# Four graph layers on one core: projection in mid-tile, addends summed by GpSimd, four mask places, first products in the drains of two to four

## The chip, the cores and the metric

The kernel runs on one core of a Trainium2 chip. The metric is device time in microseconds (us). The engines are PE (TensorE, matrix products; PEld is its weight load), DVE (VectorE), ACT (ScalarE), POOL (GpSimd) and SP (SyncE, which here only issues DMAs). Each engine works off its own instruction queue in order; semaphores tie the queues together.

## What is computed

x is 4096 x 128, adj is a 4096 x 4096 matrix of zeros and ones. Four layers follow each other, each with a residual and a layer norm. The changed stages compute the second half of the first layer, the second layer and the front of the third:

```
# layer 1: U = softmax over the neighbours; feat = (U @ x - ...) shrunk by 1e-6; then
pu = U @ feat
feat_odd2  = feat - coe[3] * pu
feat_even2 = pu + feat_odd2 * rowsum[:, None]
feat_odd2  = coe[0] * feat_odd2 + (1 - coe[0]) * h0
x = layernorm(x + coe[1] * feat_even2 + (1 - coe[1]) * feat_odd2)
# layer 2: a = adj + I, d = rsqrt(a.sum(1))
x = layernorm(x + d[:, None] * (a @ (d[:, None] * (x @ weight))) + bias)
# layer 3: h = layernorm(relu(adj @ (x @ gcn_w) + gcn_b)), then a Mamba block over h
x = layernorm(x + mamba(h))
# layer 4: a distance layer whose weights come from adj
```

## The kernel before

The 4096 rows are 32 tiles of 128 rows (`NT = 32`). **Stage a** loads adj, transposes it into a 0/1 mask of 8 bits (`mT`) and a second mask (`s1T`), writes both to DRAM, and computes the first softmax product. **Stage b** is the second product of layer 1 with its norm, and the projection of the normed rows by `W1`. **Stage c** is the product of layer 2 with its norm, and the projection by `Wg`. **Stage d** is the product of layer 3 with relu and norm; parts of the Mamba block's first chunk are laid between its tiles (`PE_D`, `ACT_D`, `DVE_D`: they name the tile before which a part runs). Then the Mamba block runs.

The order of the work is written out by hand. Every engine has, for every stage, a function `step(it, par, static)` that issues its part of tile `it`; `tiles` (L867) unrolls the first tiles, loops over the others, two a round, and unrolls `lag` further steps in which only the late parts of the last tiles are done. There is no planner. A tile of stage b goes through the engines so:

- SP (`step`, L950): the adj columns to be checked (`entries`, 1 MB), `s1T` and `mT` of the tile (512 KB each, two places each, free when the product two tiles back is done), then the tile's rows of `h0` (64 KB, after `b_x1`).
- PE (L1054): `turn` transposes the normed rows of tile it-2 (L1080); 32 matmuls by `s1T` (L1066); 32 matmuls by `s2T` (L1070); `project` multiplies the transposed rows of tile it-2 by `W1` (L1086). `project` waits for `b_low`, as bank 5 of PSUM is read until then.
- ACT (L1208): copies the transposed rows out (L1205), the first product scaled (`ta`, L1216), the projection's high half (`b_hi`, L1219), and a square root for the norm (L1201).
- DVE (`stepB`, L1469): `masks` makes `s2T` (L1502); `check` counts entries of adj that aren't 0 or 1 (L1457); `tailB` sums the two products (L1482, L1484), adds `feat`, `xs`, `k2` and `h0` in four instructions (L1485, L1486, L1487, L1489), and norms (L1461 to L1466, result `xn`, semaphore `b_x1`); `lowpart` for tile it-3 writes the projection back into `feat` (L1511) and its low half into `y1` (L1512, semaphore `b_low`).
- POOL (L1123): `xs = xn + b1row` (L1127, semaphore `b_cp`).

Stages c and d have one product a tile, by `mT` alone (L1103), so SP loads 512 KB of adj columns and 512 KB of `mT` a tile, `mT` again into two places. PE's order in them is `turn`, product, `project`. DVE's `stepC` (L1517) has `check`, three instructions that add up the addends (L1524, L1525, L1526), the norm and `lowpart`; `stepD` (L1539) has `check`, L1543, L1544, L1545 and the norm. In stage c POOL copies `xn` to `xs` (L1131). A stage's first product waits until the stage before has written its last `y` (`b_hi`, `b_low`, or `c_hi`, `c_low`).

Of the kernel before, what the change touches and what calls it, by code (L numbers as in the profile page):

```python
# [85 lines left out]
def build(nc, A, out):  # L86
    ctx = ExitStack()
    with ctx:
# [94 lines left out]

        cwrow = s1r[:, 0, 0:2 * DI * KC].bitcast(F32)
# [19 lines left out]
            "b_ldS0", "b_ldS1", "b_ldM0", "b_ldM1", "b_h0", "b_h1", "b_s2", "b_chk", "b_adj0", "b_adj1", "b_prod", "b_ta", "b_var", "b_std", "b_x1", "b_xTp", "b_xTe", "b_y", "b_hi", "b_tail", "b_low", "b_cp",  # L204
            "c_ldM0", "c_ldM1", "c_chk", "c_adj0", "c_adj1", "c_prod", "c_ta", "c_var", "c_std", "c_x", "c_xTp", "c_xTe", "c_y", "c_hi", "c_low", "c_cp", 
            "d_ldM0", "d_ldM1", "d_chk", "d_adj0", "d_adj1", "d_prod", "d_ta", "d_var", "d_std", "d_x", "d_xTp", "d_xTe", 
# [660 lines left out]
        def tiles(eng, step, n=NT, lag=0, at={}):  # L867


            start = 4 if lag else 2  # L870
            for it in range(start):
                step(it, it % 2, it)
            for stop in [*sorted(at), n]:
                with eng.Fori(start // 2, stop // 2) as i:
                    step(i * 2, 0, None)
                    step(i * 2 + 1, 1, None)
                if stop in at:
                    at[stop]()
                start = stop
            for it in range(n, n + lag):  # L880
                step(it, it % 2, it)
# [3 lines left out]
        def _(q):  # L885
# [51 lines left out]

            def entries(st, it, par, static):

                if static is None or static >= 2:  # L940
                    q.wait_ge(S[st + "_chk"], it - 1)
                elif st == "b":
                    q.wait_ge(S["a_adjT"], 4 * NT)
                else:
                    q.wait_ge(S["b_chk" if st == "c" else "c_chk"], NT)
# [4 lines left out]
            def step(it, par, static):  # L950
                entries("b", it, par, static)
                if static == 0:
                    q.wait_ge(S["a_prod"], NT)
                    q.wait_ge(S["a_s2"], NT)
                elif static == 1:
                    pass
                else:
                    q.wait_ge(S["b_prod"], it - 1)
# [5 lines left out]
                if static is None or static >= 2:  # L964
                    q.wait_ge(S["b_x1"], it - 1)
# [5 lines left out]
            for st, prev in (("c", "b"), ("d", "c")):  # L971
                def step(it, par, static):
                    entries(st, it, par, static)
                    if static == 0:
                        q.wait_ge(S[prev + "_prod"], NT)
                    elif static != 1:
                        q.wait_ge(S[st + "_prod"], it - 1)
                    passed(q)
                    q.dma_start(mT[:, par, :].bitcast(U8), stM[bass.ds(it, 1)].rearrange("o p n -> (o p) n")).then_inc(S[f"{st}_ldM{par}"], 16)
                tiles(q, step, at=between(SYNC_D, lambda k: mamba_sync(q, 0, k)) if st == "d" else {})  # L980
# [8 lines left out]
        def _(p):  # L989
# [64 lines left out]
            def step(it, par, static):  # L1054
                if static == 0:
                    p.wait_ge(S["a_spl"], NT)
                    p.wait_ge(S["a_low"], NT)
                if static is None or static >= 2:
                    turn("b", it - 2, par)
                if static is None or static < NT:  # L1060
# [4 lines left out]
                    for j in range(NT):  # L1065
                        p.matmul(PS[:, 2 * par, 0:2 * D], s1T[:, par, j * P:(j + 1) * P], y1b[:, j, :], start=(j == 0), stop=(j == NT - 1))  # L1066
                    p.wait_ge(S["b_s2"], it + 1)
# [4 lines left out]
                if static is None or static >= 2:  # L1072
# [14 lines left out]
            tiles(p, step, lag=2)  # L1087


            for st, W, y, prev in (("c", Wg, y1, "b"), ("d", None, y2, "c")):  # L1090
                def step(it, par, static):
# [3 lines left out]
                    if static is None or static >= 2:  # L1095
                        turn(st, it - 2, par)
                    if static is None or static < NT:
                        p.wait_ge(S[f"{st}_ldM{par}"], (it - par) * 8 + 16)
# [3 lines left out]
                        for j in range(NT):  # L1102
                            ins = p.matmul(PS[:, par, 0:2 * D], mT[:, par, j * P:(j + 1) * P], y[:, j, 0:2 * D], start=(j == 0), stop=(j == NT - 1))  # L1103
                        ins.then_inc(S[st + "_prod"], 1)
                    if static is None or static >= 2:
                        project(st, W, it - 2, par)
                tiles(p, step, lag=2, at=between(PE_D, lambda k: mamba_pe(p, 0, k)) if st == "d" else {})
# [6 lines left out]
        def _(g):  # L1114
# [7 lines left out]

            def step(it, par, static):  # L1123
                if static is None or static >= 2:
                    g.wait_ge(S["b_x1"], it - 1)
                    passed(g)
                    g.tensor_tensor(xs[:, bass.ds(it - 2, 1), :].rearrange("p o d -> p (o d)"), xn[:, par, :], b1row[:], ALU.add).then_inc(S["b_cp"], 1)  # L1127
# [12 lines left out]
        def _(s):  # L1140
# [67 lines left out]
            def step(it, par, static):  # L1208
                t = it - 2
                if static is None or static >= 2:  # L1210
                    evac_xT("b", t, par)
# [5 lines left out]
                if static is None or static >= 2:  # L1217
                    s.wait_ge(S["b_y"], t + 1)
                    s.activation(y1[:, bass.ds(t, 1), 0:D].rearrange("p o d -> p (o d)"), PS[:, 5, 0:D], ACT.Copy, scale=dsc[:, bass.ds(t, 1)]).then_inc(S["b_hi"], 1)  # L1219
# [374 lines left out]
```

## Time and profile before

| | us |
|---|---|
| median of 3 runs | 1616.5 (1608.73 to 1619.6) |
| the profiled execution: its time | 1615.28 |
| its span, first to last instruction | 1613.4 |
| busy in the span: PE, DVE, ACT, POOL | 1267.9, 1252.6, 609.7, 409.1 |
| mean granted clock of TensorE | 0.94 of full speed |

The stages lie one behind the other in the span: a to about 400 us, b from 407 to 684, c from 692 to 854, d from 855 to 1045, and the Mamba block and the last layer from 1045 to the end. In the timeline rows the first number is the start in us from the span's start, the second the length in us; `x32` after a row says that so many instructions are merged in it; what stands in square brackets is idle time before it and what ended that. DVE instructions overlap a little at their ends, so what one costs is read from start to start.

### The profile page before, as it was taken

To read this page: it belongs to the slowest core of one execution; us is meant where nothing else is said; L and a number is where in the kernel's file an instruction comes from. 1 tells how busy PE (TensorE), PEld (TensorE's weight loads), DVE (VectorE), ACT (ScalarE), POOL (GpSimd) and SP (SyncE) were. 2 spreads that over 40 slices of the span, in tenths; PEclk is the share of its full clock that TensorE was granted. 3 is DMA by queue.
4 is the path that set the end of the run, shared out by engine and by line. 5 is a ranking of instruction groups with operands and counts; after the bars stand their busy time and mean duration, and the time that the engine had idled before them with its cause. 6 is when DMAs were issued, how large, how long until landed. Compare 5 with 4: busy or idle time off the path is not lost. (4 is left out here: it accounts for less than half of the span.)

```text
span 1613.4 us, 27792 instructions
## 1 busy us (share of the span) xinstructions
PE 1267.9 (79%) x8498; PEld 893.1 (55%) x8498; DVE 1252.6 (78%) x2435; ACT 609.7 (38%) x965; POOL 409.1 (25%) x202
## 2 busy tenths in 40 slices
PE   6289998898888898878887986738887876987554
PEld 4278787787777777767675665513243333333122
DVE  3888878876778888857665455669989989998995
ACT  3744444443111111112221354426724753662332
POOL 0000000000000000010000000067856775785782
PEclk8699999999899999989998999879999998999898
DMA  5379888885676676556656465477867875786792
GB/s 201 110 278 334 302 301 315 313 316 206 238 258 247 245 259 247 213 180 213 212 198 202 141 205 163 157 240 256 285 216 245 274 270 197 258 274 224 259 296 72
DMA packets 97370, 379.94 MB, mean 235 GB/s; under 512 B 12186, under 2 KB 21154, under 8 KB 89122
## 3 DMA queue, kind: packets, MB, share of 16 engines
q1 hardware_dynamic: 93156, 377.24, 67.5%
q10 hardware_dynamic: 4160, 2.10, 0.4%
q8 instruction: 20, 0.33, 0.1%
q14 instruction: 34, 0.28, 0.1%
HBM read 343.09 MB, written 36.21 MB: 235 GB/s over the span
## 5 line engine op out<-in xcount | busy, mean ns | idle before, releaser
L526 POOL TENSOR_TENSOR s2T<-feat,adjt 128x1024 f32<-128x1024 f32 x128 | 381.3, 2980 | 156.5 <-DVE state L559 117.2
L399 PE MATMUL PS<-mT,idf 128*128 128x512 f32 x512 | 254.2, 630 | 125.9 <-DVE mT L562 125.9
L568 DVE TENSOR_TENSOR_SCAN y<-PS,state,s2T 128x1024 f32<-128x1024 f32 x128 | 299.2, 2340 | 28.0 <-POOL s2T L526 15.4
L1103 PE MATMUL PS<-y,mT 128*128 128x256 f16 x2048 | 247.4, 282 | 46.2 <-DMA mT<-scratch_mT 44.1
L1103 PEld LDWEIGHTS PS<-y,mT 128*128 128x128 fp8e4 x2048 | 204.2, 101 | 84.7 <-issue 54.8
L399 PEld LDWEIGHTS PS<-mT,idf 128*128 128x128 f32 x512 | 93.8, 196 | 281.7 <-DVE mT L562 196.3
L476 ACT ACTIVATE PS<-y2b,Aneg 128x1024 f32 (+1 forms) x128 | 141.7, 1115 | 185.9 <-DVE y L568 180.8
L562 DVE TENSOR_TENSOR mT<-y,adjt 128x1024 f32<-128x1024 f32 x128 | 174.2, 1362 | 17.0 <-PE PS L399 17.0
L1040 PE MATMUL PS<-y,s1T 128*128 128x262 f16 x1024 | 135.4, 280 | 52.3 <-DVEq L1393 25.6
L1127 POOL TENSOR_TENSOR xs<-xn,b1row 128x128 f32 (+1 forms) x32 | 14.5, 453 | 632.7 <-issue 389.5
L1457 DVE SCALAR_TENSOR_TENSOR adjt<-adjt 128x1024 f32<-128x1024 f32 (+1 forms) x96 | 151.4, 1577 | 11.4 <-DVE xn L1466 6.3
L1187 ACT ACTIVATE mT<-PS 128x1024 fp8e4<-128x1024 bf16 x128 | 123.8, 1020 | 42.7 <-PE PS L1026 42.4
L1201 ACT ACTIVATE rstd<-mv,sc 128x1 f32<-128x1 f32 x96 | 28.3, 295 | 292.2 <-DVE mv L1463 292.2
L1040 PEld LDWEIGHTS PS<-y,s1T 128*128 128x128 fp8e4 x1024 | 97.6, 100 | 69.6 <-issue 53.9
L1049 PE MATMUL PS<-y,s2T 128*128 128x262 f16 x1024 | 123.5, 277 | 2.7 <-DVE y L1324 2.7
L1066 PE MATMUL PS<-y1b,s1T 128*128 128x256 f16 x1024 | 119.8, 276 | 7.2 <-DVE y2b L1421 7.2
L1070 PE MATMUL PS<-y2b,s2T 128*128 128x256 f16 x1024 | 117.0, 273 | 0.0
L1066 PEld LDWEIGHTS PS<-y1b,s1T 128*128 128x128 fp8e4 x1024 | 100.5, 99 | 20.9 <-issue 7.5
L1049 PEld LDWEIGHTS PS<-y,s2T 128*128 128x128 fp8e4 x1024 | 100.2, 98 | 20.9 <-DVE y L1324 4.0
L1070 PEld LDWEIGHTS PS<-y2b,s2T 128*128 128x128 fp8e4 x1024 | 100.2, 98 | 11.6
L1026 PE MATMUL PS<-idb,adjt 128*128 128x128 bf16 x1024 | 76.1, 225 | 4.8 <-ACT mT L1187 4.8
L1026 PEld LDWEIGHTS PS<-idb,adjt 128*128 128x128 bf16 x1024 | 68.3, 101 | 8.7 <-issue 5.2
(207 smaller groups left out, 1462.0 us busy)
## 6 DMA issues: line engine op xcount, KB each, us to landing
adjt<-scratch_bc SPq DMA_DIRECT2D x256, 512.0 KB, 4.6
adjt<-in_adj_dram SPq DMA_DIRECT2D x32, 2048.0 KB, 8.5
mT<-scratch_mT SPq DMA_DIRECT2D x96, 512.0 KB, 5.0
adjt<-in_adj_dram SPq DMA_DIRECT2D x32, 1024.0 KB, 5.2
adjt<-in_adj_dram SPq DMA_DIRECT2D x64, 512.0 KB, 4.2
scratch_mT<-mT SPq DMA_DIRECT2D x32, 512.0 KB, 7.8
scratch_s1T<-s1T SPq DMA_DIRECT2D x32, 512.0 KB, 6.7
s1T<-scratch_s1T SPq DMA_DIRECT2D x32, 512.0 KB, 6.0
```

The source lines that it names most:

```text
L399: ins = p.matmul(PS[:, sums_at(h) + b, :], idf[:], hC[i % NHC][:, b * BANK:(b + 1) * BANK], start=False, stop=(n == DS - 1))
L476: s.activation(decay(i), half(dt4, a, h), ACT.Exp, scale=Aneg[:, h, n:n + 1]).then_inc(S["m_dA"], 1)
L526: g.tensor_tensor(dBu[:, i % 2, :], half(dtu4, a, h), BC[:, i % NB, 0, :], ALU.mult).then_inc(S["m_dBu"], 1)
L562: v.tensor_tensor(hC[i % NHC], hh[:, i % 4, :], BC[:, i % NB, 1, :], ALU.mult).then_inc(S["m_hC"], 1)
L568: v.tensor_tensor_scan(hh[:, i % 4, :], decay(i), dBu[:, i % 2, :], state[:, i:i + 1], ALU.mult, ALU.add).then_inc(S["m_h"], 1)
L1026: ins = p.transpose(bank[:, k * P:(k + 1) * P], tops[:, par, j * P:(j + 1) * P], idb[:])
L1040: p.matmul(PS[:, 2 * op, 0:2 * COLS], s1T[:, op, j * P:(j + 1) * P], y1[:, j, :], start=(j == 0), stop=(j == NT - 1))
L1049: ins = p.matmul(PS[:, 2 * op + 1, 0:2 * COLS], s2T[:, op, j * P:(j + 1) * P], y2[:, j, :], start=(j == 0), stop=(j == NT - 1))
L1066: p.matmul(PS[:, 2 * par, 0:2 * D], s1T[:, par, j * P:(j + 1) * P], y1b[:, j, :], start=(j == 0), stop=(j == NT - 1))
L1070: ins = p.matmul(PS[:, 2 * par + 1, 0:2 * D], s2T[:, par, j * P:(j + 1) * P], y2b[:, j, :], start=(j == 0), stop=(j == NT - 1))
L1103: ins = p.matmul(PS[:, par, 0:2 * D], mT[:, par, j * P:(j + 1) * P], y[:, j, 0:2 * D], start=(j == 0), stop=(j == NT - 1))
L1457: v.scalar_tensor_tensor(out=a, in0=a, scalar=0.0, in1=a, op0=ALU.is_gt, op1=ALU.not_equal, accum_out=cnt[:, "bcd".index(st), bass.ds(it, ...
```

## The change

In stage b, `project` is moved from the end of tile it, where it served tile it-2, to between the two products of tile it, where it serves tile it-3 (`lag` 3 instead of 2). The addends that don't depend on the product are summed into `xs` ahead of it by POOL: `own` does `xs += feat * k2` in four blocks of eight tiles, and for each tile POOL scales `h0` and adds it. DVE then needs one instruction where it had four. The loads of `h0` wait for POOL (`b_q`) instead of for `b_x1`. The projected rows are added to `xs` rather than written to `feat`, so that stage c needs two instructions of DVE where it had three. In stages c and d the masks have four places (`mT` and `s1T`), loaded up to four tiles ahead, the adj columns being issued two steps later; the PSUM banks are given back by `c_tail` and `d_tail` instead of `c_x` and `d_x`. At the end of stages b and c, `opening` issues 28 of the 32 matmuls (`HEAD`) of the next stage's tiles 0 and 1 ahead of the last transposes and projections; stage b's first product likewise runs 28 matmuls before it waits for the last four rows.

```diff
+        masks4 = [m[:, k, :] for m in (mT, s1T) for k in range(2)]
+        NM = len(masks4)
+        HEAD = NT - 4
...
-        def tiles(eng, step, n=NT, lag=0, at={}):
+        def tiles(eng, step, n=NT, lag=0, at={}, per=2, ended=None):
...
+            if ended is not None:
+                ended()
             for it in range(n, n + lag):
-                step(it, it % 2, it)
+                step(it, it % per, it)
...  SP, stage b: s1T and mT of tiles 0 and 1, and h0
-                if static == 0:
-                    q.wait_ge(S["a_prod"], NT)
-                    q.wait_ge(S["a_s2"], NT)
...
+                    q.wait_ge(S["a_prod"], NT - 1 + static)
+                    q.wait_ge(S["a_s2"], NT - 1 + static)
...
-                    q.wait_ge(S["b_x1"], it - 1)
+                    q.wait_ge(S["b_q"], it - 1)
...  SP, stages c and d
+                        if static is None or static >= NM:
+                            q.wait_ge(S[st + "_prod"], it - (NM - 1))
...
+                        q.dma_start(masks4[par].bitcast(U8), stM[bass.ds(it, 1)].rearrange("o p n -> (o p) n")).then_inc(S[f"{st}_ldM{par}"], 16)
+                    if static is None or static >= 2:
+                        entries(st, it - 2, par % 2, None if static is None else static - 2)
...  PE, stage b
+                        if static in (0, 1) and j == 0:
+                            p.wait_ge(S["a_tail"], NT - 1 + static)
+                        if static == 0 and j in (0, HEAD):
+                            p.wait_ge(S["a_low"], NT if j else HEAD)
                         p.matmul(PS[:, 2 * par, 0:2 * D], s1T[...], y1b[:, j, :], start=(j == 0), stop=(j == NT - 1))
+                if static is None or static >= 3:
+                    project("b", W1, it - 3, 1 - par)
...
-                if static is None or static >= 2:
-                    project("b", W1, it - 2, par)
+            def opening(st, prev, y):
+                def products():
+                    p.wait_ge(S[prev + "_low"], HEAD)
+                    for it in range(2):
+                        p.wait_ge(S[f"{st}_ldM{it}"], 16)
+                        p.wait_ge(S[prev + "_tail"], NT - 1 if prev == "b" else NT - 1 + it)
+                        for j in range(HEAD):
+                            p.matmul(PS[:, it, 0:2 * D], masks4[it][:, j * P:(j + 1) * P], y[:, j, 0:2 * D], start=(j == 0), stop=False)
+                return products
...
-                if st == "d" and t is not None:
-                    p.wait_ge(S["d_xTe"], t)
+                if st != "c":
+                    p.wait_ge(S[st + "_xTe"], t)
...
-                            p.wait_ge(S[st + "_x"], it - 1)
+                            p.wait_ge(S[st + "_tail"], it - 1)
...  POOL, stage b
+            def own(k):
+                r = slice(k * NT // 4, (k + 1) * NT // 4)
+                g.tensor_tensor(feat[:, r, :], feat[:, r, :], k2[...].broadcast_to([P, NT // 4, D]), ALU.mult).then_inc(S["b_own"], 1)
+                g.wait_ge(S["b_own"], 2 * k + 1)
+                g.tensor_tensor(xs[:, r, :], xs[:, r, :], feat[:, r, :], ALU.add).then_inc(S["b_own"], 1)
+            g.wait_ge(S["s_ex"], 3)
+            g.wait_ge(S["a_feat"], NT)
+            own(0)
             def step(it, par, static):
...
+                    g.wait_ge(S[f"b_h{par}"], (it - par) * 8 + 16)
+                    g.tensor_scalar(h0t[:, par, :], h0t[:, par, :], sc[:, 26:27], None, ALU.mult).then_inc(S["b_hs"], 1)
+                    g.wait_ge(S["b_own"], 2 if static is not None and static < 4 else 8)
+                    g.wait_ge(S["b_hs"], it + 1)
+                    g.tensor_tensor(tile(xs, it), tile(xs, it), h0t[:, par, :], ALU.add).then_inc(S["b_q"], 1)
+                if static in (1, 2, 3):
+                    own(static)
...  DVE, before stage b, in tailB, lowpart and stepC
+            ct(v.tensor_tensor(dinv[:], deg[:], dsc[:], ALU.mult))
+            ct(v.tensor_scalar(rsum[:], k2[:], sc[:, 27:28], coe[:, 1:2], ALU.mult, ALU.add))
...
-                ct(v.scalar_tensor_tensor(out=tb[:, D:2 * D], in0=tb[:, 0:D], scalar=sc[:, 27:28], in1=row(feat, t), ...))
-                ct(v.scalar_tensor_tensor(out=tb[:, 0:D], in0=tb[:, 0:D], scalar=coe[:, 1:2], in1=row(xs, t), ...))
-                ct(v.scalar_tensor_tensor(out=tb[:, 0:D], in0=tb[:, D:2 * D], scalar=one(k2), in1=tb[:, 0:D], ...))
-                v.wait_ge(S[f"b_h{par}"], (t - par) * 8 + 16)
-                ct(v.scalar_tensor_tensor(out=tb[:, 0:D], in0=h0t[:, par, :], scalar=sc[:, 26:27], in1=tb[:, 0:D], ...))
+                v.wait_ge(S["b_q"], t + 1)
+                ct(v.scalar_tensor_tensor(out=tb[:, 0:D], in0=tb[:, 0:D], scalar=one(rsum), in1=row(xs, t), ...))
...
-                    v.tensor_scalar(row(keep, t), PS[:, 5, 0:D], sca, None, ALU.mult)
+                    v.wait_ge(S["b_cp"], t + 1)
+                    v.scalar_tensor_tensor(out=row(xs, t), in0=PS[:, 5, 0:D], scalar=dinv[...], in1=row(xs, t), ...)
...
-                    ct(v.tensor_tensor(tb[:, 0:D], ta[:, par, 0:D], row(feat, it), ALU.add))
-                    ct(v.tensor_tensor(tb[:, 0:D], PS[:, par, 0:D], tb[:, 0:D], ALU.add))
-                    ct(v.scalar_tensor_tensor(out=tb[:, 0:D], in0=tb[:, 0:D], scalar=deg[...], in1=row(xs, it), ...))
+                    ct(v.scalar_tensor_tensor(out=tb[:, 0:D], in0=PS[:, par, 0:D], scalar=deg[...], in1=ta[:, par, 0:D], ...))
+                    v.sem_inc(S["c_tail"], 1)
+                    ct(v.tensor_tensor(tb[:, 0:D], tb[:, 0:D], row(xs, it), ALU.add))
```

ACT's part of stage b now copies the projection's high half (of tile it-3) ahead of `ta`; the scale by `deg` in stage c is moved into ACT's copy `ta`.

## Rows read from the trace of the kernel before

**Rows 1.** Busy time by stretch: us, PE, PEld, DVE, ACT, POOL, granted clock, DMA share, GB/s.
```profile
407.00:684.00 277.00, 247.51 (x2139) 212.27 (x2139) 225.52 (x481) 41.34 (x123) 14.04 (x31) 0.99 0.68 245
```

**Rows 2.** Waits from 407 to 684 us: who for whom, us in total, times, longest.
```profile
PE PS L1086 <- DVE y L1512: 28.4, 29, 2.1
```

**Rows 3.** Sum lines of DVE's tails in b, c, d: ns min/median/max, first and last start.
```profile
L1482 DVE SCALAR_TENSOR_TENSOR tails<-PS,g,ta x32: 473/480/482, 418.2 to 683.2; 128x256 f32<-128x256 f32 x32
...
L1524 DVE TENSOR_TENSOR tails<-ta,feat x32: 284/292/370, 698.3 to 847.9; 128x128 f32<-128x128 f32 x32
...
L1543 DVE SCALAR_TENSOR_TENSOR tails<-PS,sc,ta x32: 344/350/352, 859.9 to 1043.6; 128x128 f32<-128x128 f32 x32
```

**Rows 4.** Timeline of stage b, one tile, DVE and PE: start us, length us.
```profile
479.96 3.48 PEld L1070 LDWEIGHTS PS<-y2b,s2T 128*128 128x128 fp8e4 x32
...
480.42 0.35 DVE L1485 SCALAR_TENSOR_TENSOR tails<-tails,sc,feat 128x128 f32<-128x128 f32 x1 [0.17 <-DVE tails L1484]
...
482.28 0.29 DVE L1461 BATCH_NORM_STATS2 bn<-tails 128x6 f32<-128x128 f32 x1
...
484.01 0.35 DVE L1511 TENSOR_SCALAR feat<-PS,dsc 128x128 f32 x1 [0.20 <-DVE xn L1466]
...
484.53 1.22 DVE L1502 TENSOR_TENSOR s2T<-mT,s1T 128x1024 int32<-128x1024 int32 x1
484.67 0.30 PEld L1086 LDWEIGHTS PS<-W,xTt 128*128 128x128 f32 x2 [1.23 <-DVE y L1512]
...
484.89 0.14 PEld L1080 LDWEIGHTS PS<-idf,xn 128*128 128x128 f32 x1
...
485.00 3.48 PEld L1066 LDWEIGHTS PS<-y1b,s1T 128*128 128x128 fp8e4 x32
```

**Rows 5.** DMA issues from 410 to 680 us: size, median us to landing.
```profile
mT<-scratch_mT SPq DMA_DIRECT2D x30, 512.0 KB, 6.8
```

**Rows 6.** POOL's instructions by line: ns min/median/max, first and last start.
```profile
L1127 POOL TENSOR_TENSOR xs<-xn,b1row x32: 443/452/456, 430.1 to 687.4; 128x128 f32 x28, 128x128 f32<-128x128 f32 x4
...
L526 POOL TENSOR_TENSOR s2T<-feat,adjt x128: 2328/3067/3337, 1060.4 to 1581.8; 128x1024 f32<-128x1024 f32 x128
...
L1131 POOL COPY xs<-xn x32: 293/293/1347, 700.9 to 850.7; 128x128 f32 x30, 128x128 f32<-128x128 f32 x2
```

**Rows 7.** Timeline of the Mamba block, DVE and POOL side by side.
```profile
1177.49 3.06 POOL L526 TENSOR_TENSOR s2T<-feat,adjt 128x1024 f32<-128x1024 f32 x1 [3.22 <-DVE state L559]
1178.27 2.34 DVE L568 TENSOR_TENSOR_SCAN y<-PS,state,s2T 128x1024 f32<-128x1024 f32 x1
...
1184.68 2.88 POOL L526 TENSOR_TENSOR s2T<-feat,adjt 128x1024 f32<-128x1024 f32 x1 [0.68 <-DVE state L559]
...
1185.84 2.80 DVE L562 TENSOR_TENSOR mT<-y,adjt 128x1024 f32<-128x1024 f32 x1 [0.43 <-PE PS L399]
```

**Rows 8.** Timeline from 682 to 692 us: the end of stage b.
```profile
689.98 0.50 PEld L1086 LDWEIGHTS PS<-W,xTt 128*128 128x128 f32 x2 [1.35 <-ACT xTt L1205]
...
691.93 9.50 PE L1103 MATMUL PS<-y,mT 128*128 128x256 f16 x64 [1.15 <-DVE y L1512]
```

**Rows 9.** Waits from 692 to 855 us, stage c.
```profile
PE PS L1103 <- DMA mT<-scratch_mT: 25.8, 26, 2.5
```

**Rows 10.** Timeline of stage c, one tile of DVE without a wait.
```profile
813.62 0.29 DVE L1524 TENSOR_TENSOR tails<-ta,feat 128x128 f32<-128x128 f32 x1
...
814.92 0.29 DVE L1461 BATCH_NORM_STATS2 bn<-tails 128x6 f32<-128x128 f32 x1 [0.19 <-DVE tails L1526]
...
818.15 0.29 DVE L1524 TENSOR_TENSOR tails<-ta,feat 128x128 f32<-128x128 f32 x1
```

**Rows 11.** Timeline of stage d: DVE's tiles 8 and 9, the product of tile 26.
```profile
900.90 0.35 DVE L1543 SCALAR_TENSOR_TENSOR tails<-PS,sc,ta 128x128 f32<-128x128 f32 x1 [2.84 <-ACT ta L1251]
...
904.80 0.35 DVE L1543 SCALAR_TENSOR_TENSOR tails<-PS,sc,ta 128x128 f32<-128x128 f32 x1
...
1008.37 6.50 PE L1103 MATMUL PS<-y,mT 128*128 128x256 f16 x32 [2.74 <-DMA mT<-scratch_mT]
```

More of the change, by code:

```diff
@@ L865, in build @@
         block = ctx.enter_context(nc.Block())
-        def tiles(eng, step, n=NT, lag=0, at={}):
-            start = 4 if lag else 2
+        def tiles(eng, step, n=NT, lag=0, at={}, per=2, ended=None):
+            start = 4 if lag or per > 2 else 2
             for it in range(start):
-                step(it, it % 2, it)
+                step(it, it % per, it)
             for stop in [*sorted(at), n]:
-                with eng.Fori(start // 2, stop // 2) as i:
-                    step(i * 2, 0, None)
-                    step(i * 2 + 1, 1, None)
+                full = start + (stop - start) // per * per if start % per == 0 else start
+                if full > start:
+                    with eng.Fori(0, (full - start) // per) as i:
+                        for k in range(per):
+                            step(i * per + (start + k), (start + k) % per, None)
+                for it in range(full, stop):
+                    step(it, it % per, it)
                 if stop in at:
@@ L1086, in project @@
                     p.matmul(PS[:, 5, 0:D], xTt[:, par, :], W[:], start=True, stop=True).then_inc(S[st + "_y"], 1)
-            tiles(p, step, lag=2)
+            tiles(p, step, lag=3, ended=opening("c", "b", y1))
             for st, W, y, prev in (("c", Wg, y1, "b"), ("d", None, y2, "c")):
@@ L1095, in step @@
                     if static is None or static >= 2:
-                        turn(st, it - 2, par)
+                        turn(st, it - 2, par % 2)
                     if static is None or static < NT:
-                        p.wait_ge(S[f"{st}_ldM{par}"], (it - par) * 8 + 16)
+                        p.wait_ge(S[f"{st}_ldM{par}"], (it - par) * (16 // NM) + 16)
                         if static is None or static >= 2:
-                            p.wait_ge(S[st + "_x"], it - 1)
+                            p.wait_ge(S[st + "_tail"], it - 1)
                         passed(p)
-                        for j in range(NT):
-                            ins = p.matmul(PS[:, par, 0:2 * D], mT[:, par, j * P:(j + 1) * P], y[:, j, 0:2 * D], start=(j == 0), stop=(j == NT - 1))
+                        for j in range(HEAD if static in (0, 1) else 0, NT):
+                            ins = p.matmul(PS[:, par % 2, 0:2 * D], masks4[par][:, j * P:(j + 1) * P], y[:, j, 0:2 * D], start=(j == 0), stop=(j == NT - 1))
                         ins.then_inc(S[st + "_prod"], 1)
                     if static is None or static >= 2:
-                        project(st, W, it - 2, par)
-                tiles(p, step, lag=2, at=between(PE_D, lambda k: mamba_pe(p, 0, k)) if st == "d" else {})
+                        project(st, W, it - 2, par % 2)
+                if st == "d":
+                    tiles(p, step, lag=2, per=NM, at=between(PE_D, lambda k: mamba_pe(p, 0, k)))
+                else:
+                    tiles(p, step, lag=2, per=NM, ended=opening("d", "c", y2))
             p.wait_ge(S["d_xTe"], NT)
@@ L1126, in step @@
                     passed(g)
-                    g.tensor_tensor(xs[:, bass.ds(it - 2, 1), :].rearrange("p o d -> p (o d)"), xn[:, par, :], b1row[:], ALU.add).then_inc(S["b_cp"], 1)
+                    g.tensor_tensor(tile(xs, it - 2), xn[:, par, :], b1row[:], ALU.add).then_inc(S["b_cp"], 1)
             tiles(g, step, lag=2)
```

87 lines of the change are left out of this document (44 added, 43 removed).

## The prediction

> **What bounds the kernel now.** I read the busy times by stretch first. In stage b PE is busy 247.5 of 277 us and DVE 225.5, at a granted clock of 0.99 (the 2.4 GHz level nearly throughout) and a DMA share of 0.68 [rows 1]: two engines near full, so the next view is who waits for whom. There PE's `project` waits 28.4 us in 29 waits for DVE's `lowpart` [rows 2], about 1 us a tile. The starts of DVE's sum line give the tile's length: (683.2 - 418.2) / 31 = 8.55 us [rows 3]. The timeline of one tile then shows DVE going from one instruction to the next, and PE idle between its second product and the projection until L1512 is done [rows 4]. So stage b is bound by DVE, 8.55 us a tile. In stage c a tile takes (847.9 - 698.3) / 31 = 4.83 us [rows 3]; a DVE tile without a wait takes 818.15 - 813.62 = 4.53 [rows 10], and PE waits 25.8 us in 26 waits for `mT` [rows 9]: DVE, with the mask loads just behind it. In stage d the first nine intervals average (904.80 - 859.9) / 9 = 4.99 us, though a DVE tile that finds its data ready takes 904.80 - 900.90 = 3.90 [rows 3, 11]: there the mask loads bind. From tile 10 on, the Mamba parts of PE, ACT and DVE set the pace, save where a product is late.
>
> **Stage b.** DVE loses three of four adding instructions. The four take 482.28 - 480.42 = 1.86 us, 0.465 each [rows 4], so 1.40 go. `lowpart`'s two instructions took 484.53 - 484.01 = 0.52 us [rows 4]; the new one reads `xs` as well, and two waits come in (`b_q` in `tailB`, `b_cp` in `lowpart`): +0.2 at most. DVE: 8.55 - 1.40 + 0.20 = 7.35 us a tile. PE: two products of 3.48 us, from `project` to `turn` 0.22, from `turn` to the product 0.11 [rows 4], 7.29 in all; with semaphore and loop work, which I bound at 0 to 0.3, 7.3 to 7.6. `project` in mid-tile serves tile it-3, whose transposed rows ACT copied, and whose predecessor's low half DVE wrote, a tile before; it waits for nothing. `turn` then becomes what is late next: it needs `xn` of tile it-2, which DVE finishes some 2 us ahead at these lengths.
>
> The loads of a tile are issued when the product two tiles back is done, and `mT` lands 6.8 us later behind 1 MB of adj [rows 5], inside a tile of 7.4 or more. `h0` now queues behind the two masks instead of ahead of them, and lands with them; what waits for it is POOL, a tile ahead of DVE. ACT writes the high half ahead of `ta`, which waits for the product anyway: nothing.
>
> POOL gets a scale (as a one-input copy, 0.29 us, or as an add, 0.45) and an add (0.45) a tile, beside the add it has [rows 6]: 1.3 us in a tile, with its own time hidden. What may not be hidden is what it does to DVE. The trace shows it: a DVE product of two SBUF tiles that began at 1185.84, while POOL was at work from 1184.68 to 1187.56, took 2.80 us, and the same amount of work takes 1.22 [rows 7, 4]; a scan with one input in PSUM, begun while POOL was at work, kept to 2.34 [rows 7]. The other way round, POOL's copy of 0.293 us took 1.347 once [rows 6]. So an instruction of DVE with two SBUF inputs (`masks`, `check`, two adds) stands still behind one of POOL. If scale and one add met such an instruction in every tile, DVE would need 7.35 + 2 x 0.45 = 8.25 us. I take 7.7: PE's upper 7.6 and a little; for when DVE is held up it falls behind the DMA landing that starts POOL, and POOL then meets norm and `lowpart`, which have one SBUF input. Gain: 31 x (8.55 - 7.7) = 26 us, between 31 x 0.3 = 9 and 31 x 1.15 = 36 (7.4 a tile).
>
> The Trainium skill says the same of the cause: in "SBUF — State Buffer", section "Who interferes with whom", whichever of GpSimd and a DVE instruction with two SBUF inputs comes first has the shared port pair for its whole length, and the other is blocked fully. By that rule taken for every meeting, b's gain would be the 9 us; by the overlap that I read from the rows it is 26.
>
> **The opening of b.** `own` adds eight POOL instructions of 1024 elements, at least 2.33 us each [rows 6], 18.6 us in the first four tiles, with DVE's instructions between them. In a tile DVE has some 4.2 us with two SBUF inputs and 3.1 without; 4 x 3.1 = 12.4 can pass beside POOL, 6.2 can't. I take +5 (first transposes have slack), bounds 0 and 18.6. The 28 matmuls begun early gain nothing: the second product waits for `masks` of tile 0, which stands behind DVE's work per stage, two small instructions longer now.
>
> **The drains.** From b's last sum to c's first are 698.3 - 683.2 = 15.1 us, from c's to d's 12.0 [rows 3]. After it, b's end is: 56 matmuls of 3.48 / 32, 6.1 us; three projections in a row, each waiting for the low half before, 691.93 - 689.98 = 1.95 each [rows 8], 5.9; four matmuls and ACT's copy, 1.0. That is 13.0 from the last product, 12.3 from the last sum: -2.8. At c's end two projections remain: 6.1 + 3.9 + 1.0 = 11.0, some 10 from the sum: -2. Together -5; bounds 0 (the projections stand behind the 6.1 us) and -8.
>
> **Stage c.** Three instructions took 814.92 - 813.62 = 1.30 [rows 10]; two take 0.87, so DVE needs 4.1 to 4.2. PE: 3.48 + 0.33 [rows 4] and up to 0.3, 3.8 to 4.1. The mask loads, two tiles further ahead, stop counting. I take 4.25: 31 x 0.58 = 18 us; bounds 0 (another load late instead) and 31 x 0.73 = 22.6. The adj loads now stand behind masks in SP's queue, but their places come free two tiles ahead as before.
>
> **Stage d.** Nine intervals from 4.99 to 3.90: 9.8 us. At tile 26 PE waited 2.74 us for `mT`, and the product then took 6.50 us instead of about 3.65, nearly all at the lower clock level, 1.2 GHz, after that idle time [rows 11]; tile 30 is one more like it. Some of this lies beside DVE's Mamba parts: I take 3 us each. Together 16; bounds 0 and 22.
>
> **Sum:** -26 + 5 - 5 - 18 - 16 = -60 against the profiled execution's 1615.28, 1555; the median of the runs is 1.2 higher, so 1556. The Mamba block is not touched.
>
> **Rivals.** (1) POOL meets DVE in every tile: 8.25 us in b, -9, and +10 in the opening; with the rest, -38: 1578. For it: [rows 7]; against: the retreat described. Chance 0.20. (2) In c and d the adj loads take the masks' place as what is late: -60 + 34 = -26, 1590. For it: the order in SP's queue; against: 26 waits for `mT`, none for adj, in [rows 9]'s view. Chance 0.12. (3) POOL never matters and b runs at 7.4: -36 - 8 - 22 - 18 = -84, 1532. Chance 0.14. (4) The projection in mid-tile still waits, b stays at 8.55, the change there doing less than it says: -60 + 26 = -34 with the opening, 1582. Chance 0.05. (5) Slower: each of POOL's three instructions holds DVE up by 1.35 us, the longest copy of [rows 6]. Then b has 7.35 + 4.05 = 11.4 us a tile, +88, the opening +18.6, the rest -39: 1684. It decides from 9.2 us a tile, 0.6 us for each POOL instruction; a POOL add takes 0.45, which speaks against. Chance 0.03.
>
> **Numbers.** My forecast, 1556, has a chance of 0.46; its own range is 1545 to 1570. From 1538 to 1590 the range takes in it, (1), (2) and (4), leaving out most of (3), and (5). A measurement here can tell 1%, 16 us, from nothing: below 1600 faster, 0.93; between, 0.04 (the edges of 2 and 4); slower, 0.03.
>
> **What would show it.** Right: in b, starts of DVE's sum 7.6 to 7.8 apart, no wait of PE for `lowpart`, PE's idle time a wait for `xn` or none; `check` or `masks` stretched in the first four tiles only; in c 4.2 to 4.3 with no wait for masks; in d 3.9 in tiles 0 to 9; 13 us from b's last product to c's first sum. Wrong: DVE's two-input instructions stretched in every tile of b (1); waits for adj in c and d (2); PE waiting in mid-tile (4).

## The result, and the profile after

The changed kernel takes 1557.8 us (median of 4 runs, 1555.32 to 1560.07) against 1613.5 us before (1608.73 to 1619.6, now of 4 runs): a ratio of 0.9652, 95% interval 0.9611 to 0.9694. Timed again later, beside the last three experiments, it took 1555.9 us. The profiled execution took 1556.0 us with a span of 1554.2, against 1613.4 before. The rows below are its answers to those of before. In its kernel L1082 and L1089 are the two products of b, L1113 is `project`, L1107 `turn` and L1130 the product of c and d; on DVE L1551 is `masks`, L1509 `check`, L1534, L1574 and L1593 the sums that open a tail, L1518 writes `xn`, and L1562 is the last instruction of `lowpart`.

Busy time by stretch, for stages b, c and d: us, PE, PEld, DVE, ACT, POOL, granted clock, DMA share, GB/s.

```profile
405.00:655.00 250.00, 238.42 (x2113) 208.20 (x2114) 202.69 (x389) 39.16 (x126) 78.34 (x103) 0.97 0.80 277
667.00:801.00 134.00, 126.12 (x1067) 106.86 (x1065) 95.65 (x281) 37.25 (x123) 10.22 (x31) 0.97 0.74 245
811.00:985.00 174.00, 144.73 (x1047) 110.48 (x1047) 103.84 (x287) 73.97 (x129) 0.00 (x0) 0.94 0.51 176
```

Against [rows 1], PE is busy 95% of stage b instead of 89%, in 27 us less; POOL's 78 us hold time in which it stood still, as will be seen. The sum lines of DVE's tails (ns min/median/max, first and last start) answer to [rows 3]:

```profile
L1534 DVE SCALAR_TENSOR_TENSOR tails<-PS,g,ta x32: 474/480/483, 421.0 to 655.4; 128x256 f32<-128x256 f32 x32
L1574 DVE SCALAR_TENSOR_TENSOR tails<-PS,deg,ta x32: 341/347/351, 667.5 to 800.2; 128x128 f32<-128x128 f32 x32
L1593 DVE SCALAR_TENSOR_TENSOR tails<-PS,sc,ta x32: 345/350/351, 811.0 to 984.2; 128x128 f32<-128x128 f32 x32
```

By their starts, b went from 265.0 to 234.4 us (first to last sum), the drain to c from 15.1 to 12.1, c from 149.6 to 132.8, the drain to d from 12.1 to 10.8, d from 183.7 to 173.2. What follows d is 569.8 us before and 570.0 after.

The waits in b of TensorE and VectorE (455 to 655 us), then of TensorE in c and in d: who for whom, us in total, times, longest.

```profile
PE PS L1107 <- DVE xn L1518: 0.8, 4, 0.3
DVE rstd L1517 <- ACT rstd L1252: 9.8, 27, 0.4
...
DVE s2T L1551 <- issue: 4.4, 13, 0.4
...
PE PS L1113 <- DVE y L1562: 5.6, 14, 0.5
PE PS L1107 <- DVE xn L1518: 2.0, 1, 2.0
...
PE PS L1107 <- ACT f2row L1296: 17.9, 10, 6.5
PE PS L1107 <- DVE xn L1518: 10.2, 6, 3.7
```

The 28.4 us of [rows 2] and the 25.8 us of [rows 9] are gone, and no wait for a mask is left in c or d. The opening of b, DVE and POOL (start us, length us):

```profile
410.27 1.90 POOL L1156 TENSOR_TENSOR feat<-feat,k 128x1024 f32<-128x1024 f32 x1 [370.67 <-DVEq L1501]
410.41 2.83 DVE L1551 TENSOR_TENSOR s2T<-mT,s1T 128x1024 int32<-128x1024 int32 x1 [0.29 <-DVE rsum L1500]
412.24 3.20 POOL L1158 TENSOR_TENSOR xs<-xs,feat 128x1024 f32<-128x1024 f32 x1
413.17 4.43 DVE L1509 SCALAR_TENSOR_TENSOR adjt<-adjt 128x2048 f32<-128x2048 f32 x1
415.44 3.71 POOL L1168 TENSOR_SCALAR tails<-tails,sc 128x128 f32<-128x128 f32 x1
...
417.52 1.21 DVE L1551 TENSOR_TENSOR s2T<-mT,s1T 128x1024 int32<-128x1024 int32 x1
418.66 2.37 DVE L1509 SCALAR_TENSOR_TENSOR adjt<-adjt 128x2048 f32<-128x2048 f32 x1
```

POOL's piece begins 0.14 us ahead of the mask operation, which then takes 2.83 us instead of 1.22; the check takes 4.43 instead of 2.28. But POOL's scale of 0.6 us takes 3.71: released at 415.44, it stands behind the check, and the next mask, back to back with that check, goes ahead of it and keeps its 1.21. In a steady tile the pieces lie beside DVE's norm:

```profile
506.41 2.28 DVE L1509 SCALAR_TENSOR_TENSOR adjt<-adjt 128x2048 f32<-128x2048 f32 x1
507.87 0.39 PE L1113 MATMUL PS<-W,xTt 128*128 128x128 f32 x2
508.10 3.66 PE L1089 MATMUL PS<-y2b,s2T 128*128 128x256 f16 x32
508.62 0.48 DVE L1534 SCALAR_TENSOR_TENSOR tails<-PS,g,ta 128x256 f32<-128x256 f32 x1
510.36 0.60 POOL L1168 TENSOR_SCALAR tails<-tails,sc 128x128 f32<-128x128 f32 x1 [5.61 <-DMA tails<-in_L_gnn_h_dram]
511.23 0.41 POOL L1172 TENSOR_TENSOR xs<-xs,tails 128x128 f32 x1 [0.27 <-POOL tails L1168]
511.43 0.35 DVE L1518 TENSOR_SCALAR xn<-tails,mv,rstd 128x128 f32<-128x128 f32 x1
511.84 0.33 PE L1107 MATMUL PS<-idf,xn 128*128 128x128 f32 x1
512.00 3.66 PE L1082 MATMUL PS<-y1b,s1T 128*128 128x256 f16 x32
512.04 0.45 POOL L1178 TENSOR_TENSOR xs<-xn,b1row 128x128 f32 x1 [0.40 <-DVE xn L1518]
515.96 0.48 DVE L1534 SCALAR_TENSOR_TENSOR tails<-PS,g,ta 128x256 f32<-128x256 f32 x1
```

DVE's sum comes again after 515.96 - 508.62 = 7.34 us. From tail 4 to tail 30 such intervals alternate between 7.35 and 7.6 or so, with a mean of 7.53 us (8.65 before, counted the same way). The longer one holds DVE's wait named "issue" in the rows of waits, about 0.34 us before the mask of every second tile; the loop makes two tiles a round.

### The profile page after: what moved, and what is told of

It reads as the page before. It is cut to its first block and busy times, and to the rows that moved or that the text cites. A ratio compares the mean times of both kernels' runs of the same rounds, so it can differ in the third digit from the quotient of the medians.

```text
span 1554.2 us, 27807 instructions
## 1 busy us (share of the span) xinstructions
PE 1260.5 (81%) x8498; PEld 890.9 (57%) x8498; DVE 1219.4 (78%) x2309; ACT 608.9 (39%) x965; POOL 469.8 (30%) x274
## 5 line engine op out<-in xcount | busy, mean ns | idle before, releaser
L573 DVE TENSOR_TENSOR_SCAN y<-PS,state,s2T 128x1024 f32<-128x1024 f32 x128 | 299.0, 2339 | 27.8 <-POOL s2T L531 15.1
L1509 DVE SCALAR_TENSOR_TENSOR adjt<-adjt 128x1024 f32<-128x1024 f32 (+1 forms) x96 | 154.1, 1605 | 11.6 <-DVE xn L1518 6.6
L1054 PEld LDWEIGHTS PS<-y,s1T 128*128 128x128 fp8e4 x1024 | 97.6, 100 | 69.5 <-issue 53.7
L1130 PE MATMUL PS<-y,s1T 128*128 128x256 f16 x1024 | 127.2, 287 | 0.0
L1089 PE MATMUL PS<-y2b,s2T 128*128 128x256 f16 x1024 | 119.9, 277 | 6.0 <-DVE s2T L1551 6.0
L1082 PE MATMUL PS<-y1b,s1T 128*128 128x256 f16 x1024 | 117.6, 273 | 4.1 <-DVE y2b L1471 4.1
L1156 POOL TENSOR_TENSOR feat<-feat,k 128x1024 f32<-128x1024 f32 x4 | 7.7, 1918 | 370.7 <-DVEq L1501 370.7
L1130 PEld LDWEIGHTS PS<-y,s1T 128*128 128x128 fp8e4 x1024 | 105.5, 103 | 16.7 <-issue 0.3
L1089 PEld LDWEIGHTS PS<-y2b,s2T 128*128 128x128 fp8e4 x1024 | 101.7, 99 | 19.0 <-issue 6.4
L1082 PEld LDWEIGHTS PS<-y1b,s1T 128*128 128x128 fp8e4 x1024 | 99.2, 98 | 16.4 <-DVE y2b L1471 4.4
L1130 PE MATMUL PS<-y,mT 128*128 128x256 f16 x912 | 105.3, 274 | 2.2 <-DVE y L1562 2.2
L1130 PEld LDWEIGHTS PS<-y,mT 128*128 128x128 fp8e4 x912 | 88.7, 98 | 13.5 <-issue 2.8
```

Of the source, the lines that this page charges most:

```text
L573: v.tensor_tensor_scan(hh[:, i % 4, :], decay(i), dBu[:, i % 2, :], state[:, i:i + 1], ALU.mult, ALU.add).then_inc(S["m_h"], 1)
L1054: p.matmul(PS[:, 2 * op, 0:2 * COLS], s1T[:, op, j * P:(j + 1) * P], y1[:, j, :], start=(j == 0), stop=(j == NT - 1))
L1089: ins = p.matmul(PS[:, 2 * par + 1, 0:2 * D], s2T[:, par, j * P:(j + 1) * P], y2b[:, j, :], start=(j == 0), stop=(j == NT - 1))
L1130: ins = p.matmul(PS[:, par % 2, 0:2 * D], masks4[par][:, j * P:(j + 1) * P], y[:, j, 0:2 * D], start=(j == 0), stop=(j == NT - 1))
L1509: v.scalar_tensor_tensor(out=a, in0=a, scalar=0.0, in1=a, op0=ALU.is_gt, op1=ALU.not_equal, accum_out=cnt[:, "bcd".index(st), bass.ds(it, ...
```

## The experiments

The theory was the prediction's: b gains because VectorE loses additions, c and d because the masks come early, the drains because of the moved products. The main rival was that the place of the projection on TensorE's queue makes b's gain.

**The projection back at the tile's end.**

```diff
-                if static is None or static >= 3:
-                    project("b", W1, it - 3, 1 - par)
...
+                if static is None or static >= 2:
+                    project("b", W1, it - 2, par)
```

> The changed kernel with one part undone: in stage b the projection stands behind the second product again, for the tile two back, and ScalarE's high part behind its eviction. The changed kernel takes 1557.8 us and 7.50 us a tile in steady b (1555.32 to 1560.07). Theory A, VectorE and the products together set the tile and the place of the projection matters little once VectorE's tail is short: the wait of the projection for the low part, 0.9 us a tile before, shrinks with the tail, 0 to 0.3 us a tile, so 1557 to 1567 us. Rival B, the mid-tile place is what bought stage b's gain: the whole 0.9 us comes back on TensorE's queue, 8.4 us a tile, 28 x 0.9 = 25 us, so 1580 to 1586 us.

It took 1554.9 us (ratio to before 0.9628, 0.9599 to 0.9657), and the tile 7.50 us. The projection's new place gives nothing here; the drain from b to c is even 0.9 us shorter without it (11.2 us).

**The additions back on VectorE.**

```diff
-                v.wait_ge(S["b_q"], t + 1)
-                ct(v.scalar_tensor_tensor(out=tb[:, 0:D], in0=tb[:, 0:D], scalar=one(rsum), in1=row(xs, t), op0=ALU.mult, op1=ALU.add))
+                ct(v.scalar_tensor_tensor(out=tb[:, D:2 * D], in0=tb[:, 0:D], scalar=sc[:, 27:28], in1=row(feat, t), op0=ALU.mult, op1=ALU.add))
...
+                ct(v.scalar_tensor_tensor(out=tb[:, 0:D], in0=h0t[:, par, :], scalar=sc[:, 26:27], in1=tb[:, 0:D], op0=ALU.mult, op1=ALU.add))
```

> The changed kernel with VectorE doing the four additions of stage b's tail again (the learned feature, the input, k2 and h0), and GpSimd with only its add of the bias; the mid-tile projection, the four mask places and the moved products stay. Theory A, the additions were VectorE's floor in b: three instructions of 0.3 to 0.4 us more per tile, that is 7.5 + 1.2 = 8.6 to 8.7 us a tile, + 32 to 36 us over 28 tiles, less what GpSimd's four large pieces cost in b's opening (tail 4 moved from 453.2 to 455.6 us by them, in spite of an earlier start): 1580 to 1592 us, tail 4 near 447 to 450 us. Rival B, TensorE's queue was the bound and the projection's new place freed it: 7.6 to 7.8 us a tile, 1557 to 1567 us.

It took 1589.4 us (0.9834, 0.9807 to 0.9861). A tile takes 8.94 us, more than the 8.65 of before, though the projection stands in mid-tile. TensorE's waits in b (460 to 690 us) show why:

```profile
PE PS L1107 <- DVE xn L1504: 33.1, 24, 1.9
```

The wait of [rows 2] has only changed its place: now `turn` waits for `xn`. With the long tail on VectorE the mid-tile place does not help either, and with the short one both places give 7.5 us: b's gain is the additions'. Why a tile takes 0.29 us more than before wasn't separated.

**The masks asked for late.**

```diff
                         if static is None or static >= 2:
+                            entries(st, it, par % 2, static)
+                            q.wait_ge(S[st + "_prod"], it - 1)
-                        if static is None or static >= NM:
-                            q.wait_ge(S[st + "_prod"], it - (NM - 1))
```

> The changed kernel with the mask loads of stages c and d asked for as late as before: SP first asks for the check's columns of a tile, then for its mask after the product two tiles back, though four places are there; the first two masks of each stage and the moved products stay. Theory A, the mask's landing ended TensorE's waits of c only because the load was late; without the early loads c goes back towards 4.8 us a tile, 4.27 + 0.4 to 0.55, 28 x 0.5 = + 14 us, and d's tiles 0 to 9 from 4.25 to 4.6 to 5.0, + 4 to + 7: 1572 to 1580 us. Rival B, c and d gained from VectorE's shorter tail alone: the wait for the mask stays under VectorE's 4.27 us, 1556 to 1561 us.

It took 1590.5 us (0.9851, 0.9813 to 0.9889): the early loads are worth 33 us, where theory A had 14 to 22: 22.6 us more in c and 12.7 in d, first to last sum. TensorE's waits for masks are back, here in c from 667 to 801 us:

```profile
PE PS L1130 <- DMA s1T<-scratch_mT: 10.3, 8, 2.3
PE PS L1130 <- DMA mT<-scratch_mT: 10.1, 9, 2.3
```

And one product behind such a wait, in the timeline, with its granted clock (third column from the end) by stretch:

```profile
704.36 5.32 PE L1130 MATMUL PS<-y,mT 128*128 128x256 f16 x32 [2.34 <-DMA mT<-scratch_mT]
```

```profile
704.40:709.50 5.10, 5.10 (x32) 3.94 (x33) 1.72 (x4) 0.00 (x0) 0.29 (x1) 0.67 0.73 237
```

The wait costs twice: after 2.34 us without work the product has a mean clock of 0.67, some of it at the 1.2 GHz level, and takes 5.32 us instead of 3.66. First to last sum, c takes 155.4 us, more than the 149.6 of before, with VectorE's tail shorter. The excess lies in the first eight intervals (44.2 us against 36.9), three of them of 7.4 to 8.2 us; what makes these worse than before wasn't separated.

**The moved products taken back.**

```diff
-            tiles(p, step, lag=3, ended=opening("c", "b", y1))
+            tiles(p, step, lag=3)
...
-                        for j in range(HEAD if static in (0, 1) else 0, NT):
+                        for j in range(NT):
```

> The changed kernel without the 2 x 28 products moved into the drains before c and d; the first two tiles of c and d do all 32 blocks again. In the changed kernel the time from the last tail of b to the first of c is 12.08 us against 15.05 before, from c to d 10.75 against 12.07. Theory A, the moved products are what shortened the drains, and as the first two masks still come early, half to all of the 4.3 us comes back: 1559.5 to 1563 us, both drains longer. Rival B, the drains are held by the last tails, projections and low parts, and the early mask loads alone gave the gain: 1557 to 1559 us.

It took 1558.4 us (0.9638, 0.961 to 0.9666): no difference that can be measured. The drains do get longer, 14.6 and 12.9 us instead of 12.1 and 10.8; so theory A's mechanism is there, and without the moved products the drains are about those of before (15.1 and 12.1). But the time comes back behind them: sum 1 to sum 2 of c takes 3.56 us without the moved products and 5.73 with them (d: 4.12 and 5.52). From the changed kernel's timeline, start of c:

```profile
666.00 1.87 PE L1130 MATMUL PS<-y,mT 128*128 128x256 f16 x8 [1.29 <-DVE y L1562]
669.86 0.47 PE L1107 MATMUL PS<-idf,xn 128*128 128x128 f32 x1 [2.00 <-DVE xn L1518]
670.13 6.16 PE L1130 MATMUL PS<-y,s1T 128*128 128x256 f16 x32
```

```profile
670.20:676.10 5.90, 5.90 (x33) 4.33 (x32) 3.65 (x10) 0.46 (x2) 1.31 (x2) 0.57 0.78 249
```

Having done most of tiles 0 and 1 early, TensorE comes to `turn` of tile 0, waits for `xn`, and does tile 2's product at a granted clock of 0.57, nearly all at the 1.2 GHz level: 6.16 us. From b's last sum to c's fifth are 29.2 us with the moved products and 29.6 without.

**GpSimd's large pieces left out.** The edit drops `own(k)` and the waits for it.

> The changed kernel without GpSimd's eight large pieces (the feature times k2, and its sum into the addend), so the output lacks that addend; GpSimd's scaling of h0, its addition and its bias row stay. In the changed kernel the instructions of VectorE beside these pieces are long (a mask 2.83 us instead of 1.22, a check 4.43 instead of 2.29) and tail 4 starts 45.2 us after VectorE's last small operation of stage a (410.41 to 455.61). Theory A, the two engines shut each other out at a shared port, and the opening pays for each long piece: tail 4 starts 36 to 39 us after, the total falls by 6 to 9 us, 1549 to 1552 us. Rival B, the opening is held by the loads of its masks and the half clock of the first product, the long instructions lie beside that: tail 4 within 2 us of 45.2, 1555.5 to 1558 us.

It took 1553.3 us (0.9617, 0.9583 to 0.965). Counted from the first mask operation of b, tail 4 starts after 39.9 us (409.55 to 449.49), against 45.2; so the pieces cost 5.3 us of the opening's trace, theory A's mechanism, below its size. In total 2.6 to 4.5 us came off, between the two theories.

**Half a check in b.** The edit is `a = adjt[:, par, 0:1024]`.

> The changed kernel whose check in stage b looks at 1024 of the 2048 columns that it should (the flag lacks the rest); the loads are as they were. VectorE has 1.1 us less per tile of b. In the changed kernel b takes 7.50 us a tile, with VectorE back to back and TensorE nearly so. Theory A, both engines end near the same time and TensorE's own work (0.27 + 3.5 + 0.39 + 3.5 us) is a floor of 7.3 us: 7.30 to 7.40 us a tile, 3 to 6 us in all with a microsecond in the opening, 1551 to 1555 us. Rival B, VectorE alone is the bound: 6.4 to 7.0 us a tile, 14 us or more, 1544 us or less.

It took 1546.6 us (0.9577, 0.9543 to 0.961). Late in b VectorE's tiles take 7.31 to 7.33 us one after the other, theory A's floor of TensorE, which has no idle time left from 470 to 640 us:

```profile
470.00:640.00 170.00, 170.00 (x1559) 153.15 (x1557) 121.40 (x281) 31.21 (x93) 71.01 (x70) 1.00 0.81 295
```

Just behind the opening VectorE's tiles take 6.5 to 6.8 us, rival B's rate, until it has caught up with TensorE. The total gain of some 10 us lies between the two forecasts: theory A had put the opening at a microsecond, and it gave 5.5 (first mask to tail 4, 39.7). So TensorE's 7.3 us is the floor of a steady tile, 0.2 us under the changed kernel's 7.53.

**GpSimd's scale released at the check.**

```diff
                     g.wait_ge(S[f"b_h{par}"], (it - par) * 8 + 16)
+                    g.wait_ge(S["b_s2"], it + 1)
```

> The changed kernel whose scaling of h0 on GpSimd also waits for the tile's mask operation on VectorE, so that it is released while VectorE begins its check (two SBUF operands, 2.28 us) and not, as now, by the landing of h0 beside VectorE's short steps of the tail. Theory A, where the pieces meet decides their price: the check or the mask is drawn out or GpSimd's scaling is held until the check ends, and GpSimd's three pieces (0.61, 0.41, 0.45 us) then stand before VectorE's tail: 7.8 to 8.3 us a tile, + 8 to + 22 us, 1566 to 1580 us. Rival B, small pieces on GpSimd cost VectorE nothing wherever they fall, as VectorE wins the port when its instructions stand back to back: 7.5 us a tile, 1556 to 1560 us.

It took 1554.0 us (0.9626, 0.9589 to 0.9664) at 7.49 us a tile: no dearer, as rival B said, and 2 us under its range. One tile of it:

```profile
513.65 2.28 DVE L1510 SCALAR_TENSOR_TENSOR adjt<-adjt 128x2048 f32<-128x2048 f32 x1
513.94 2.47 POOL L1169 TENSOR_SCALAR tails<-tails,sc 128x128 f32<-128x128 f32 x1 [3.67 <-DVE s2T L1552]
515.86 0.48 DVE L1535 SCALAR_TENSOR_TENSOR tails<-PS,g,ta 128x256 f32<-128x256 f32 x1
```

It is POOL that stands still, 2.47 us for 0.6 us of work (its median over the 32 tiles), until the check is over; DVE's check, which began 0.29 us earlier, keeps its 2.28 us, and its sum, with an input in PSUM, starts at once. Theory A's hold-up of POOL is there, its price is not.

**The semaphores fused, tile 2's product ahead of the transpose.**

```diff
-                ct(v.scalar_tensor_tensor(... in0=PS[...], ... in1=ta[...] ...))
-                v.sem_inc(S["c_tail"], 1)
+                v.scalar_tensor_tensor(... in0=PS[...], ... in1=ta[...] ...).then_inc(S["c_tail"], 1)
+                v.wait_ge(S["c_tail"], it + 1)
```

The same stands in b and d; in tile 2 of c and d `turn` comes behind the product.

> The changed kernel with two edits. The three semaphore instructions behind the first sum of a tail (stages b, c and d) are dropped, and the sum itself raises the semaphore that TensorE and ScalarE wait for; the step from a sum to the next operation took 0.50 us with the separate instruction and 0.38 without. And in tile 2 of c and d the product stands ahead of the transpose of tile 0, as its wait for that transpose left TensorE idle for 2.0 to 3.4 us and at the 1.2 GHz level for the product (6.05 and 5.94 us instead of 3.5). Theory A, VectorE is the bound of c (4.28 us a tile) and of d's first ten tiles (4.16): 0.12 us a tile there, 29 x 0.12 + 7 x 0.12 = 4.3 us, and 1.5 us at each stage's start, with 0 to 2 us in b: 1549 to 1553 us, c 4.15 to 4.17 us a tile. Rival B, TensorE or the product's release bounds c and d: 4.25 us or more a tile, and only the two starts gain, 1554 to 1557 us.

It took 1546.4 us (0.9571, 0.954 to 0.9602), the fastest kernel here that leaves nothing out, 9.5 us under the changed one as timed later (1555.9). Its c:

```profile
L1576 DVE SCALAR_TENSOR_TENSOR tails<-PS,deg,ta x32: 342/346/352, 663.3 to 791.1; 128x128 f32<-128x128 f32 x32
```

Steady c tiles take 4.20 us instead of 4.28, d's first ones 3.90 and 4.31 instead of 4.00 and 4.32, and b's 7.38 instead of 7.53, which theory A had put at little. At the start of c the second interval is 3.42 us instead of 5.73, and from b's last sum to c's fifth are 26.1 us: tile 2's product no longer waits for `turn`. By these intervals (in d 4.01 us instead of 5.52) the new order of tile 2 is worth about 3.8 us, and the fused semaphores the rest. Whether the moved products now pay is not shown, as no run has this kernel without them. Up to d's last sum the trace is 12.1 us ahead of the changed kernel's (972.1 against 984.2), but what follows d took 574.1 us instead of 570.0; three other traces show such 573 to 574 us too, and the cause is open.

**Three more, timed beside the changed kernel.** The changed kernel again:

> The changed kernel itself, timed beside the three that follow, as their differences are of a few microseconds and executions of one kernel lie up to 6 us apart. 1554 to 1559 us. If it came out near 1548 us, the gain of the kernel with the fused semaphores (1546.4 us) would be the chip's and not the edit's; by the tiles of its trace (c 4.20 instead of 4.28, b 7.35 instead of 7.50 us) it is the edit's.

1555.9 us (0.9635, 0.9608 to 0.9663): the gain of the fused semaphores is the edit's. Then that kernel with the large pieces spread over stage a, `own(k)` for four tiles behind `g.wait_ge(S["a_low"], 4 * (k + 1))`:

> The kernel with the fused semaphores (1546.4 us), with GpSimd's large pieces taken out of b's opening: in stage a it scales and adds the feature for four tiles at a time, as soon as their feature and their low part are done (seven pieces; the eighth behind tile 3 of b), with k2 of these tiles worked out by GpSimd itself. Theory A, the large pieces cost b's opening 4.7 us (45.2 against 40.5 us from stage a's last operation to tail 4, shown by leaving them out), and stage a, where TensorE is busy 264 of 290 us and VectorE 228, hides VectorE's waits of up to 1.2 us for a piece: 1541 to 1544 us. Rival B, stage a pays for them: 7 pieces hold VectorE 1 to 2 us each where its chain of small steps sets TensorE's pace, so + 3 to + 10 us in a, 1545 to 1552 us.

1559.6 us (0.9658, 0.9631 to 0.9684): rival B, 7.6 us beyond its end. (The 40.5 us quoted there were counted from an earlier instruction; from the first mask it is 39.9.) The opening does fall, to 39.5 us, but b's first mask operation starts at 426.58 instead of 411.06. TensorE's waits from 100 to 390 us, with the pieces and without:

```profile
PE PS L1055 <- DVEq L1453: 32.4, 13, 3.7
```

```profile
PE PS L1054 <- DVEq L1445: 25.1, 14, 2.1
```

And the same 290 us by engine, again with and without:

```profile
100.00:390.00 290.00, 257.64 (x2618) 224.88 (x2616) 230.89 (x605) 129.71 (x187) 21.07 (x18) 0.96 0.82 299
```

```profile
100.00:390.00 290.00, 264.89 (x2751) 232.30 (x2749) 228.09 (x621) 139.93 (x200) 0.00 (x0) 0.99 0.84 307
```

Stage a has idle time on VectorE, but VectorE's small steps stand between TensorE's products. With the pieces TensorE waits for them 7.3 us longer, up to 3.7 us at a time, and its granted clock falls from 0.99 to 0.96; b's start moves by 15.5 us for seven pieces. How the 15.5 us divide between the waits and the clock wasn't separated. And the fused kernel with the projection at the tile's end:

> The kernel with the fused semaphores (1546.4 us), with stage b's projection back at the end of a tile, for the tile two back. With the changed kernel that move alone left b at 7.50 us a tile and shortened the drain from b to c from 12.1 to 11.2 us. Theory A, the place of the projection does not matter to a tile as long as VectorE's tail is over before TensorE comes to it: b at 7.35 us a tile, the drain 0.5 to 1 us shorter, 1544 to 1547 us. Rival B, with VectorE at 7.23 to 7.47 us TensorE's queue is the bound, and a projection that waits for the low part at a tile's end shows: 7.45 us or more, 1548 to 1552 us.

1548.3 us (0.958, 0.9551 to 0.9608), against 1546.4 not to be told apart. Its b tile takes 7.45 us instead of 7.38, rival B's figure, so with a still shorter tail on VectorE the mid-tile place is worth a little: b is 2.8 us longer from first mask to last sum, the drain to c 0.9 shorter (10.8 us instead of 11.7). All three edits together:

> The fused semaphores, the projection at a tile's end and GpSimd's large pieces in stage a, together. Theory A, the gains lie in different places (each tile of b, c and d; the drain; the opening of b) and add up: 1540 to 1544 us. Rival B, stage a pays for the pieces: 1545 to 1552 us.

1557.2 us (0.9635, 0.9607 to 0.9662): rival B, again beyond its end; stage a pays here as well, with b's first mask operation at 423.33.

## Why the prediction was right, and where its terms were off

The total, 1556 us, came out: the profiled execution lost 59.2 us, and 60 were forecast. That the two agree so closely is luck: the gain of b was put some 6 us too small, those of d, c and the drains 5.5, 1.2 and 0.7 us too large, and these errors cancel.

- **Stage b, -26 and +5 for the opening.** From its first mask operation to the last sum, b is 27.2 us shorter, not 21. The mechanism held: the additions are the gain, DVE comes to 7.35 us in every other tile, as worked out, and POOL's pieces lie beside the norm. The step that missed is its size: 7.7 us a tile was taken, 7.53 measured, against 8.65 rather than the mean of 8.55, which has the last interval of 5.06 us in it, behind which no further tile stood. The 7.53 holds the "issue" time of every second tile, which the working of DVE's 7.35 did not count. It lies between the forecast and rival 3's 7.4. The opening's +5 was right: 5.3 by the kernel without the pieces.
- **Mid-tile projection.** "It waits for nothing" was so, but the step counted for nothing: at the tile's end it costs the same in this kernel. Rival 4 didn't come.
- **GpSimd and VectorE.** Rival 1 didn't come: check and masks are undisturbed in steady tiles, and stretched in the opening only (the last at 445.76). The prediction argued that POOL would fall into the norm by the timing of its DMA; the run with the scale at the check shows that this was not needed, as POOL, coming second, stands still at no cost to VectorE. By the Trainium skill ("SBUF — State Buffer", "Who interferes with whom"), the first to come has the shared port pair for its whole length: the opening's rows agree (POOL first by 0.14 us, the mask 1.6 us longer), and so does the check at 513.65, first by 0.29 us. The mask at 417.52, which went ahead of a POOL instruction already waiting, shows one case in which VectorE's next instruction, back to back, kept it.
- **The drains, -5.** They were 3.0 and 1.3 us shorter (2.8 and 2 were forecast), but their worth was missed: about 2.2 and 1.4 us came back in tile 2 of c and of d, its product at the 1.2 GHz level. A wait that the prediction didn't see took the place of the work: `turn` for `xn` of tile 0.
- **Stage c, -18.** -16.8, with the steady tile at 4.28 as taken, and 2.2 us lost in tile 2. The prediction had DVE bound c with the masks just behind; the run with the late loads shows that the gain needs the masks early: without that c is 22.6 us longer. What the dropped instruction of VectorE gives by itself in c no run shows. Rival 2 didn't come: VectorE waits 0.2 us for adj in c, and TensorE for no load.
- **Stage d, -16.** -10.5. The floor of 3.90 us was one interval [rows 11]; its neighbours are longer by turns (4.00 and 4.32 after; the separate semaphore instruction has 0.1 us of the shorter, by the fused kernel's 3.90 and 4.31), and tile 2's interval of 5.52 brings the mean of the nine to 4.25. That is 6.6 us instead of 9.8. The last six intervals, with tiles 26 and 30 in them, gave 5.8, close to the 6 taken. Tiles 9 to 25, counted at nothing, are 1.9 us longer: about 0.1 us of the semaphore in most tiles, a gain of 0.5 in tile 10, and above all tile 23, 6.88 us instead of 5.38, whose product ran at a granted clock of 0.54 behind 6.46 us of waiting for ACT.

## What to carry to other kernels

An engine's share of a stage is not its slack: what counts is what stands behind its instruction (seven pieces of GpSimd, put into a stage in which VectorE was 79% busy, cost 15.5 us). Price a semaphore instruction in the chain of the bounding engine like arithmetic (here 0.50 us from a sum to the next start instead of 0.38), and let the instruction that makes the data raise the semaphore. Work moved into a drain bought nothing measurable here, as the engine that had done it then stood waiting; look at the first wait behind it.

## What was not expected of the hardware

- GpSimd's one-input scale of 128x128 took 0.60 us, more than its add of two inputs (0.41 to 0.45) and twice its copy (0.293, [rows 6]).
- `xn`, with one SBUF tile as input, took 0.63 us instead of 0.35 beside a GpSimd piece in b's opening; the prediction had let such forms pass. The Trainium skill ("SBUF — State Buffer", "Who interferes with whom") counts `tensor_scalar` among the operations that can, under conditions, take the shared pair, which fits: `xn` began inside a GpSimd piece and ended 0.08 us behind it.
- Several products of 3.66 us took 5.3 to 6.5 us behind idle times of 2.0 to 6.5 us. Which tiles of d are hit differs with the kernel: tile 23's interval is 6.88 us in the changed kernel (6.91 in its second trace) and 5.60 without the moved products, tile 16's 7.20 in both traces and 8.65.
